# Routed slots of 256 rows with the expert's gate and up weights as TensorE's fixed operand

### Which function is being tuned?

```python
def _ffn(x, w1, w2, w3):
    return silu(x @ w1.T) * (x @ w3.T) @ w2.T

x = x + attention(layernorm(x))                   # causal, one head, 4 x 1024 x 128
xf = layernorm(x).reshape(-1, 128)
shared = sum(_ffn(xf, sw1[i], sw2[i], sw3[i]) for i in range(2))
rw, sel = top_k(xf @ router_w.T + expert_bias, 2)
rw = softmax(rw)
combine = einsum('tk,tke->te', rw, one_hot(sel, 8))
routed = sum(combine[:, e:e+1] * _ffn(xf, w1[e], w2[e], w3[e]) for e in range(8))
out = x + routed + shared
```

### Which lines change?

The regions are padded to 256 rows, and a slot is 256 rows of one expert; there are always 39 slots. For each slot ScalarE copies the expert's gate and up weights (high and low part) into one of two buffers. TensorE takes them as the fixed operand in twelve products with 256 columns of transposed rows, whose results are the hidden units down the partitions. These are the fixed operand of the down products as they are. The gathered rows lie two to a partition, buffers of rows, indices and weights go round in four, and VectorE waits for the scatters where GpSimd had waited.

```diff
-    SLOTS = 4 * -(-((KTOP * NTOK + E * (P - 1)) // P) // 4)
+    SLOTS = (KTOP * NTOK + E * (R - 1)) // R          # R = 2 * P; TURNS = -(-SLOTS // 4)
...
-        ehT = [sb(f"ehT{n}", [P, 512]) for n in range(2)]
-        yrow = [sb(f"yrow{n}", [P, 2, C]) for n in range(2)]
+        w_slot = [sb(f"w_slot{n}", [P, 4, 2, P], F32R) for n in range(2)]
+        yrow = [sb(f"yrow{n}", [P, 2, C]) for n in range(4)]
...
+        def slot_dram(r):
+            return xbuf[r, :].rearrange("(p t) c -> p t c", t=2)
...
# SyncE
-                for k in range(2):
-                    r = sp.value_load(slot_ri[0:1, bass.ds(2 * p + k, 1)], min_val=0, max_val=E * REGION + 7 * P)
-                    q = 2 * par + k
-                    sp.dma_start(xg[:, q, :], xbuf[bass.ds(r, P), :]).then_inc(s_xg[q], 16)
+                r = sp.value_load(slot_ri[0:1, bass.ds(p, 1)], min_val=0, max_val=END)
+                sp.dma_start(xg[q][:], slot_dram(bass.ds(r, R))).then_inc(s_xg[q], 16)
...
# GpSimd
-            send_y(0, 0)
-            with pl.Fori(0, PAIRS // 2 - 1) as i:
-                send_y(i, 1)
-                sent_y(i, 0)
-                send_y(i, 2)
-                sent_y(i, 1)
+            with pl.Fori(0, TURNS - 1) as i:
+                for q in range(4):
+                    send_y(i, q)
...
# ScalarE
-            def h_out(i, off):
-                p, par = 2 * i + off, off % 2
-                act.wait_ge(S["eth"], done(p))
-                act.wait_ge(S["ey"], done(p - 2))
-                act.activation(ehT[par][:], bank(1), ACT.Copy).then_inc(S["ehT"], 1)
+            def w_copy(i, off, word):
+
+                p, par = 4 * i + off, off % 2
+                ex = bass.ds(act.snap((word >> (3 * off)) & 7), 1)
+                act.wait_ge(S["eh"], done(p - 2))
+                alone(act)
+                act.activation(w_slot[par][:], w_parts[:, NSH:NX][:, ex, :, :, :].rearrange("p o m s c -> p (o m) s c"),
+                               ACT.Copy).then_inc(S["wslot"], 1)
...
+            with act.Fori(0, TURNS - 1) as i:
+                word = turn_word(i)
+                for off in range(4):
+                    x_out(i, off + 2)
+                    e_silu(i, off + 1)
+                    w_copy(i, off + 3, word)
...
# VectorE
-                ve.wait_ge(S["ysent"], done(p - 2))
+                if not first:
+                    ve.wait_ge(s_yw[q], (i + off // 4) * 2 * 16)
...
# TensorE
-                for k in range(both):
-                    ex, c = expert(word, off, k), slice(k * P, (k + 1) * P)
-                    w = [w_parts[:, NSH:NX, :, s, :][:, ex, :, :].rearrange("p o m c -> p (o m) c") for s in range(2)]
-                    dst = bank(2 + 2 * par + k).rearrange("p (m c) -> p m c", c=P)
-                    last = product(dst, gT_hi[par][:, c], gT_lo[par][:, c], w[0], w[1])
+                for m in range(4):
+                    last = product(bank(slot_banks(par)[m // 2], R, m % 2 * R), w_slot[par][:, m, 0, :], w_slot[par][:, m, 1, :],
+                                   gT_hi[par][:], gT_lo[par][:])
...
-                for j in range(2 * both):
-                    last = pe.transpose(bank(1, P, j * P), ehid[par][:, j * P:(j + 1) * P], ident[:])
-                last.then_inc(S["eth"], 1)
...
-                        last = pe.matmul(bank(6 + par, C, k * C), ehT[par][:, (2 * k + j) * P:(2 * k + j + 1) * P],
-                                         w[:, e, :].rearrange("p o c -> p (o c)"), start=j == 0, stop=j == 1)
+                        last = pe.matmul(bank(6 + par, C, t * C), ehid[par][:, j * R + t * P:j * R + t * P + P], w,
+                                         start=j == 0, stop=j == 1)
...
+            with pe.Fori(0, TURNS - 1) as i:
+                ex = experts(i)
+                for off in range(4):
+                    x_transpose(i, off + 2)
+                    e_up(i, off + 1)
+                    e_down(i, off, ex[off])
```

More of the change, by code:

```diff
@@ L52, in build @@
     KTOP = 2
-    REGION = NTOK + P
+    R = 2 * P
+    REGION = NTOK + R
     ROW = C + 2
-    SLOTS = 4 * -(-((KTOP * NTOK + E * (P - 1)) // P) // 4)
-    PAIRS = SLOTS // 2
-    SPARE = SLOTS - KTOP * NTOK // P
+    SLOTS = (KTOP * NTOK + E * (R - 1)) // R
+    SPARE = SLOTS - KTOP * NTOK // R
+    TURNS = -(-SLOTS // 4)
+    LAST = SLOTS - 1
     GT = 4
@@ L64, in build @@
     SCALE = float(C) ** -0.5
-    assert C == P and HID == 2 * P and SPARE <= 8 and E == 8 and SLOTS % 4 == 0 and TB == 8 and NSH == 2
+    assert C == P and HID == 2 * P and E == 8 and SLOTS % 4 == 3 and TB == 8 and NSH == 2
     assert wall.shape[2] == WCOLS
@@ L98, in build @@
         region0 = sb("region0", [P, E])
-        padrow = sb("padrow", [P, ROW])
+        padrow = sb("padrow", [P, 2, ROW])
         stats = sb("stats", [P, TB, 6])
@@ L149, in build @@
         slot_t = sb("slot_t", [1, SLOTS])
-        slot_w = sb("slot_w", [1, SLOTS + 8])
-        step_w = sb("step_w", [1, PAIRS // 2])
-        step_wi = sb("step_wi", [1, PAIRS // 2], I32)
+        slot_w = sb("slot_w", [1, 4 * TURNS + 4])
+        step_w = sb("step_w", [1, TURNS])
+        step_wi = sb("step_wi", [1, TURNS], I32)
         slot_ri = sb("slot_ri", [1, SLOTS], I32)
-        xg = sb("xg", [P, 4, ROW])
-        ids = sb("ids", [P, SLOTS], I32)
-        wts = sb("wts", [P, SLOTS])
+        xg = [sb(f"xg{n}", [P, 2, ROW]) for n in range(4)]
+        ids = [sb(f"ids{n}", [P, 2], I32) for n in range(4)]
+        wts = [sb(f"wts{n}", [P, 2]) for n in range(4)]
         gT_hi = [sb(f"gT_hi{n}", [P, 2 * P], F32R) for n in range(2)]
@@ L160, in build @@
         ehid = [sb(f"ehid{n}", [P, 512]) for n in range(2)]
-        ehT = [sb(f"ehT{n}", [P, 512]) for n in range(2)]
-        yrow = [sb(f"yrow{n}", [P, 2, C]) for n in range(2)]
-        yid = [sb(f"yid{n}", [P, 2], I32) for n in range(2)]
+        w_slot = [sb(f"w_slot{n}", [P, 4, 2, P], F32R) for n in range(2)]
+        yrow = [sb(f"yrow{n}", [P, 2, C]) for n in range(4)]
+        yid = [sb(f"yid{n}", [P, 2], I32) for n in range(4)]
         takers = [xn] + [a for row in xrow for a in row] + v_sb
@@ L206, in down_bank, with slot_banks @@
             return 4 if g % 2 == 0 or (g == NG - 1 and t >= GT // 2) else 1
[L208 to L216, removed]
+        def slot_banks(par):
+            return (4, 5) if par == 0 else (2, 3)
+        def slot_dram(r):
+            return xbuf[r, :].rearrange("(p t) c -> p t c", t=2)
         def rstd_of(b):
@@ L249, in build @@
             "gu silu mul dn addb "
-            "padpos tabr tab tx xhi emeta eh esilu emul eth ehT ey eyout yid ysent yall fin").split()}
+            "padpos tabr tab tx xhi emeta wslot eh esilu emul ey eyout yid yall fin").split()}
         def after(eng, name, n):
@@ L276, in _ @@
             sp.wait_ge(S["const"], 1)
[L277 to L281, removed]
+            for n in range(SPARE):
+                r = E * REGION + n * R
+                sp.dma_start(slot_dram(slice(r, r + R)), padrow[:]).then_inc(s_pad0, 16)
+            sp.wait_ge(s_pad0, SPARE * 16)
             sp.wait_ge(S["padpos"], 1)
             for e in range(E):
-                r = sp.value_load(padpos[0:1, e:e + 1], min_val=0, max_val=E * REGION - P)
-                sp.dma_start(xbuf[bass.ds(r, P), :], padrow[:]).then_inc(s_padw, 16)
+                r = sp.value_load(padpos[0:1, e:e + 1], min_val=0, max_val=E * REGION - R)
+                sp.dma_start(slot_dram(bass.ds(r, R)), padrow[:]).then_inc(s_padw, 16)
             sp.wait_ge(S["tabr"], 1)
-            first = [sp.value_load(slot_ri[0:1, q:q + 1], min_val=0, max_val=E * REGION + 7 * P) for q in range(4)]
+            END = E * REGION + (SPARE - 1) * R
+            first = [sp.value_load(slot_ri[0:1, q:q + 1], min_val=0, max_val=END) for q in range(4)]
             sp.wait_ge(s_padw, E * 16)
@@ L292, in _, with load_slot @@
             for q in range(4):
-                sp.dma_start(xg[:, q, :], xbuf[bass.ds(first[q], P), :]).then_inc(s_xg[q], 16)
-            def load_slots(i, off):
-                p, par = 2 * i + off, off % 2
-                sp.wait_ge(S["tx"], done(p - 2))
-                sp.wait_ge(S["emeta"], done(p - 2))
-                for k in range(2):
-                    r = sp.value_load(slot_ri[0:1, bass.ds(2 * p + k, 1)], min_val=0, max_val=E * REGION + 7 * P)
-                    q = 2 * par + k
-                    sp.dma_start(xg[:, q, :], xbuf[bass.ds(r, P), :]).then_inc(s_xg[q], 16)
-            with sp.Fori(0, PAIRS // 2 - 1) as i:
-                load_slots(i, 2)
-                load_slots(i, 3)
+                sp.dma_start(xg[q][:], slot_dram(bass.ds(first[q], R))).then_inc(s_xg[q], 16)
+            def load_slot(i, q):
+                p = 4 * i + q
+                sp.wait_ge(S["tx"], done(p - 4))
+                sp.wait_ge(S["emeta"], done(p - 4))
+                r = sp.value_load(slot_ri[0:1, bass.ds(p, 1)], min_val=0, max_val=END)
```

(251 more changed lines are left out.)

4 lines of the change are left out of this document (1 added, 3 removed).

### Where does the old version spend its time?

The page is one execution under the profiler, slowest core; times in us unless marked ns, Lnnn a source line. Parts: engine busy times, 40 slices in busy tenths (PEclk is TensorE's granted clock), DMA queues, the critical chain, the costliest instruction groups (busy, mean ns, idle before and its releaser), DMA issues.

```text
span 321.3 us, 7877 instructions
## 1 busy us (share of the span) xinstructions
PE 304.5 (95%) x2017; PEld 254.0 (79%) x2018; DVE 207.8 (65%) x751; ACT 158.8 (49%) x321; POOL 153.1 (48%) x178
## 2 busy tenths in 40 slices
PE   1999889999999998999999999999999999999996
PEld 1666766787778687888886978888888888888885
DVE  5557789677575867667845555655655555555885
ACT  1696488557836466532333545454454544443320
POOL 6200307476747566576600366675666666671000
PEclk9999999999999999999999999999999999999999
DMA  7922133101101011111311232332323232105992
GB/s 187 326 69 67 34 95 97 45 25 44 42 27 51 25 60 33 36 42 60 101 35 41 61 83 82 86 88 82 82 78 92 71 97 78 41 30 155 301 264 65
DMA packets 36789, 27.14 MB, mean 84 GB/s; under 512 B 4370, under 2 KB 33428, under 8 KB 36768
## 3 DMA queue, kind: packets, MB, share of 16 engines
q1 hardware_dynamic: 32416, 18.40, 22.1%
q0 software_dynamic: 4352, 8.47, 7.7%
HBM read 15.23 MB, written 12.14 MB: 85 GB/s over the span
## 4 chain that ended last, share of the span: by engine, by line
PE 83%; DVE 6%; DMA 3%; ACT 3%; issue 2%; POOL 1%; SPq 1%; DVEq 0%; POOLq 0%
PE ps L913 10%; PE ps L914 9%; PE ps L915 9%; PE ps L1062 9%; PE ps L977 9%; PE ps L1138 8%; PE ps L950 7%; PE ps L964 5%; PE ps L1126 4%; PE ps L932 3%; PE ps L1105 2%; PE ps L998 2%; ACT prob L432 2%; DMA smalls<-small 2%; PE ps L936 2%
## 5 line engine op out<-in xcount | busy, mean ns | idle before, releaser
L388 POOL DMA_INDIRECT ybuf<-yrow,yid x72 | 70.8, 983 | 59.6 <-DVE yrow L839 42.1
L367 POOL DMA_INDIRECT xbuf<-xrow,pos x64 | 63.5, 992 | 21.3 <-issue 18.0
L828 DVE TENSOR_TENSOR ehid<-esil,ps 128x512 f32<-128x512 f32 x36 | 24.8, 688 | 33.3 <-ACT esil L541 32.2
L506 ACT ACTIVATE sil<-ps 128x512 f32<-128x512 f32 x32 | 19.2, 599 | 46.7 <-PE ps L915 46.6
L541 ACT ACTIVATE esil<-ps 128x512 f32<-128x512 f32 x36 | 21.5, 597 | 40.9 <-PE ps L915 40.9
L977 PE MATMUL ps<-v_sb,pT 128*128 128x129 f32 x288 | 37.9, 277 | 0.6 <-DVE x_all L614 0.4
L1138 PE MATMUL ps<-w_dn,ehT 128*128 x284 | 37.6, 275 | 0.0
L950 PE MATMUL ps<-xT,yT 128*128 128x512 f32 (+3 forms) x96 | 37.2, 497 | 0.0
L977 PEld LDWEIGHTS ps<-v_sb,pT 128*128 128x128 f32 x288 | 34.8, 192 | 1.9 <-issue 1.0
L432 ACT ACTIVATE prob<-ps,nmax 128x128 f32<-128x128 f32 (+7 forms) x32 | 23.7, 742 | 24.7 <-DVE nmax L603 24.6
L374 POOL TENSOR_TENSOR rstd<-veps,mhalf 128x4 f32<-128x4 f32 (+1 forms) x8 | 11.1, 1393 | 49.6 <-DVE veps L630 49.6
(11 more groups left out here) (140 smaller groups left out, 586.5 us busy)
## 6 DMA issues: line engine op xcount, KB each, us to landing
xg<-xbuf SPq DMA_DIRECT2D x72, 65.0 KB, 1.9
raw<-wall SPq DMA_DIRECT2D x10, 256.0 KB, 2.7
xrow<-ybuf SPq DMA_DIRECT2D x8, 256.0 KB, 5.6
out<-x_all SPq DMA_DIRECT2D x7, 256.0 KB, 3.8
x_all<-x SPq DMA_DIRECT2D x3, 512.0 KB, 7.9
w_dn<-wall SPq DMA_DIRECT2D x1, 1280.0 KB, 8.1
ybuf<-yrow,yid POOLq DMA_INDIRECT x72, 2.4
xbuf<-padrow SPq DMA_DIRECT2D x16, 65.0 KB, 1.9
```

Of the source, the lines that this page charges most:

```text
L367: pl.indirect_dma_start(out=xbuf, out_offset=bass.IndirectOffsetOnAxis(ap=pos[:, g, n:n + 1], axis=0), in_=xrow[k][b % 2][:, tile, :], in_ ...
L388: pl.indirect_dma_start(out=ybuf, out_offset=bass.IndirectOffsetOnAxis(ap=yid[par][:, k:k + 1], axis=0), in_=yrow[par][:, k, :], in_offset ...
L828: ve.tensor_tensor(slots(ehid[par][:]), slots(esil[par][:]), halves(pair_banks(par), 1), ALU.mult).then_inc(S["emul"], 1)
```

### How fast was the old version?

| | before |
|---|---|
| median of 3 runs | 323.06 us (322.22 to 324.49) |
| the profiled execution's own time | 323.11 us |
| its span | 321.3 us |
| TensorE matmul, busy | 304.5 us (95%) |
| VectorE, busy | 207.8 us (65%) |
| ScalarE, busy | 158.8 us (49%) |
| GpSimd, busy | 153.1 us (48%) |
| TensorE's share of the chain that ended last | 83% |
| scatters of result rows (L388) | 72, 0.983 us each |
| granted TensorE clock | 1.0 in the windows of 160 to 321 us |

### What was predicted before the run?

TensorE was taken to bound the routed slots' stage: 39 slots at 2.45 to 2.75 us, 96 to 107 us against 107. The upper half, 3.5 us less, gave 319.5 us, 8 times in 10 between 314 and 326.

### What happened to the run time?

Change in run time: -3.7%.

| | before | after |
|---|---|---|
| median | 323.75 us (322.22 to 324.49, 4 runs) | 311.70 us (311.09 to 312.13, 4 runs) |
| span of the profiled execution | 321.3 us | 309.3 us |
| TensorE matmul, busy | 304.5 us | 294.7 us |
| ScalarE, busy | 158.8 us | 176.9 us |
| first routed transpose to first shared down product behind the stage | 168.45 to 285.77 us, 117.3 us | 167.85 to 273.76 us, 105.9 us |

The ratio is 0.9626, with a 95% interval from 0.9597 to 0.9656: 12 us less. Of the 12.0 us by which the spans differ, 11.4 lie in the stage of the routed slots. From its end to the end of the span both kernels take 35.5 us.

The account below looks back on a forecast made before the run.

Parts of the forecast that it names:

- the main mechanism: Stage of the routed slots: TensorE bounds it, and the four transposes of the hidden product, 0.43 us, are removed.
- First mis-sized term: TensorE's up products per slot: twelve of 256 columns cost 1.3 to 1.6 us against 1.41 for six of 512.
- the upper half: Stage of the routed slots: the upper part of 96 to 107 us, for the weight loads, 3.5 us less.
- the upper bound: Products of 256 columns priced like the down products' eight halves, 0.13 us each: twelve cost 1.6 us.
- the lower bound: Products of 256 columns priced like the four transposes, 0.11 us each by their starts: twelve cost 1.3 us.
- Second mis-sized term: Stage before: a pair of 128-row slots takes about 3.0 us, from ten pairs in 30 us.
- Padding: Stage of the routed slots: all 39 slots of 256 rows run, where 35.5 pairs ran.
- ScalarE's copy: Weights copied per slot: 1.1 us, with the silu 2.1 us of ScalarE, below TensorE.
- The time outside the stage: What stands before and after the stage of the routed slots stays.
- The rival that didn't happen: GpSimd's scatters take over the stage: 2.85 us per slot, 111 us, kernel 327 us; held less likely.

### Why was the prediction wrong in size?

The prediction was 319.5 us, between 314 and 326, faster by more than 1% as the likeliest case. Measured were 311.7 us against 323.75, 12 us less. The direction and the main mechanism were right; two terms of the sum were mis-sized, both the same way.

**The main cause.** TensorE bounds the stage of the routed slots, and it no longer transposes the hidden product, because the products come out transposed. With the four transposes put back alone, and nothing reading what they write, the changed kernel took 328.5 us, 16.8 more and 1.4% slower than before: it is the time on TensorE that counts. The prediction priced them at 0.43 us; the run gives 16.8 / 39 = 0.43.

**First mis-sized term: the products of 256 columns.** The prediction put twelve of them at 1.3 to 1.6 us against 1.41 for six of 512 columns, and chose the upper half "for the weight loads". Its forecast of 3.5 us less means a slot of 2.65 us, which holds 0.08 us for that on top of 3.0 - 0.43 = 2.57. This step failed: 0.02 us came. The products start 0.12 us apart where those of 512 columns start 0.23 us apart, and the whole part takes 1.51 us against 1.49. The kernel before, with its products cut in two in the same way (and one fixed expert), took 320.2 us against 319.8 uncut. The halves of the down products that served as the upper bound, 1.06 us in all, were read from first start to last end; the next work started 0.89 us after their first, so they cost 0.11 each, no more than the lower bound. The Trainium skill, "TensorE: Matmul & The Clock Gate", section "Step-by-step: what each phase is for", says that the engine pulls a weight load ahead of products in flight, so that the next weights load while the present product runs. The trace agrees: weight loads of 0.19 us and products 0.12 us apart. Too high by 0.06 us, 39 times: 2.3 us.

**Second mis-sized term, and the larger: the pauses, which the sum has nowhere.** The prediction took 3.0 us for an old pair, with a pause or without, and built the new slot on it. Four pairs from 202.84 to 215.15 us take 3.08 us each on average; ten pairs counted in a window of 30 us can't tell that from 3.0. A pair without a pause takes 2.96 us, and in every fourth pair, once per pass of TensorE's loop, there is a pause of 0.5 us. There the engine's sequencer branches, loads the table word (0.30 us) and computes addresses, and is late for the products. Before, the products needed such addresses right behind the branch. With one fixed expert, and so without load and addresses, the kernel before took 319.8 us in place of 324.1 (the kernel before on the same chip), 4.3 less. The changed kernel reads its gate and up weights from fixed buffers, its loop has the same branch and load, and its slots are 2.54 us apart without a longer one: the sequencer computes the down addresses while the 1.5 us of products run. So an old pair was too low by 0.08 us, 35.5 times, 2.8 us, and a new slot too high by the other 0.05 us of its 0.11, 39 times, 2.0 us. Both terms put right, the sum gives some 312.4 us.

**What was right.** Padding costs full slots: 3.5 more at 2.54 us are 8.9 us given back, and four slots fewer made the kernel 10.4 us faster, at 301.3 us. ScalarE's copy of 1.05 us (estimated at 1.1) stays behind TensorE: without it the kernel took 311.1 us. The time outside the stage stayed, but for 0.6 us ahead of it. The traces don't show that as a gain of the change: the stage starts at 167.9 to 168.5 us in those of the kernel before and its two variants, and at 167.9 to 168.2 in those of the changed kernel and its three.

**The rival that didn't happen.** It had GpSimd take over at 2.85 us per slot, with 327 us. Its price took the 1.55 us between two scatters for GpSimd's own time. But in 33 of the 36 pairs before, the first scatter starts 0.84 to 0.87 us after VectorE has finished the weighted rows: GpSimd was waiting for them. In the changed kernel scatters start 1.28 to 1.30 us apart where nothing holds them, 2.57 us per slot, and TensorE needs 2.54. So the rival was nearer than the measured time suggests. The first slot's scatters start 1.3 us after its weighted rows (176.5 and 175.2 us), the last slot's 3.6 us (275.1 and 271.5), so GpSimd falls behind by some 2.3 us over the stage. TensorE shows no pause for it: the row buffers go round in four, and the last scatter starts at 276.4 us, with shared experts to work off until 309.3. No run put the wait for landed scatters back on GpSimd, so what its removal is worth isn't shown.

**The account.** The stage of the routed slots shrank by 11.4 us. Transposes 35.5 x 0.43 = -15.3 us; padding +8.9; products of 256 columns +0.4; copy 0; pauses -5.3. That makes -11.3. The pauses are counted in the two traces as what the distances between TensorE's rows of work hold beyond the usual: 6.2 us in the stage before, 0.9 in the stage after. One fixed expert takes 3.9 us off the stage before, so most of the 5.3 are register work. The rest is mainly two pauses at the stage's start, of 0.7 us (products from 170.60, next transposes only at 172.78) and of 0.5 us (transposes at 191.42, held by the landing of gathered rows). The run with the fixed expert has both as well, the changed kernel has two of 0.4 us at the start in their place, and why wasn't followed up.

### What carries over to other kernels?

Where TensorE bounds a stage, ask which operand to fix so that the result comes out in the layout that the next product wants: a transpose saved is worth its full start-to-start time, and another engine with idle time can pay for it with a copy. Price a row of matmuls from its first start to the start of what follows, never to its last end, and take the period of a loop over a whole number of its passes. Where addresses come from registers, look for a pause once per pass, and put work with constant addresses right behind the loop's branch, as the changed kernel's loop has it (this order by itself wasn't tried).

### What did the runs show of the hardware?

Cutting fp32r products from 512 to 256 columns, with twice the weight loads, moved the kernel by 0.4 us over the 213 products that were cut, 2 ns each, which can't be told from zero; the granted clock was 1.0 in both runs. (fp32r is the type of the high and low parts.) A loop turn on TensorE's sequencer (branch 0.22 us, table load 0.30 to 0.41 us in the rows shown, then about 0.1 us for each register step) takes longer than the 0.89 us of products that were queued ahead of it, and then shows on the array as 0.5 us; with the load and the address steps taken away 0.1 us of it is left. GpSimd's indirect scatters of 128 rows take 0.98 us each and start no closer than 1.28 us in either trace. Two per slot make 2.57 us, just above TensorE's 2.54, so by this estimate a faster slot on TensorE alone would bring little more; no run tried it.
